# Linear attention and a selective scan in one kernel: a reordering around the start of the scan

## What was changed

The softplus of the first tile follows x_proj directly: its product (D0) goes ahead of the gate's product and of the first z product. In ScalarE's list the decays of unit 0 stand ahead of the evacuation of T0, and z tiles and the second tile's softplus follow a unit later. In VectorE's list the gate's copy and the second form of dt*u stand behind the first scan. B of unit 2 comes by transfer, not by TensorE and a copy of ScalarE, and the transfers' order is C before B. In the attention, the `columns` of layer 0 stand behind the scaling of the attention's product.

```diff
-        FIRST_Z_AT = (0, 2)
-        P_BEHIND = [[], [], [], [], [], [0], [1], [2, 3, 4, 5, 6, 7]]
+        FIRST_Z_AT, FIRST_D_AT = (1, 3), 2
+        P_BEHIND = [[], [], [], [], [], [0], [1, 2], [3, 4, 5, 6, 7]]
...
 # sync: transfers
-            later = [k for k in ON_DVE if k not in SPREAD]
-            for part, g in ([pg for i, k in enumerate(later) for pg in (("B", k), ("C", i))] + [("C", g) for g in range(len(later), NG)]
-                            + [("B", SPREAD[0])]):
+            later = ON_DVE[1:]
+            for part, g in ([pg for i, k in enumerate(later) for pg in (("C", i), ("B", k))] + [("C", g) for g in range(len(later), NG)]
+                            + [("B", 0)]):
...
 # tensor
+            pe.wait_ge(*is_evacuated("P"))
+            run("D0", [0])
+
+            pe.wait_ge(S["conv_tap"], 3 * CT)
+            for t in range(TT):
+                mm = pe.transpose(bT_bank[:, t * XP:(t + 1) * XP], xd[0:XP, t * P:(t + 1) * P], ident[0:XP, 0:XP])
+            mm.then_inc(S["bT_mm"], 1)
+            for n in range(NU):
+                row = ident[0:XP, R + n:R + n + 1].to_broadcast([XP, P])
+                mm = pe.matmul(spread_rows[:, n, :], row, xd[0:XP, :], start=True, stop=True)
+            mm.then_inc(S["b_mm"], 1)
             pe.wait_ge(S["gate_done"], 1)
             for m in range(DT):
                 mm = pe.matmul(gate_bank[:, m * P:(m + 1) * P], gatev[:, m:m + 1].to_broadcast([P, P]), ident[:, :], start=True, stop=True)
             mm.then_inc(S["gate_mm"], 1)
-            pe.wait_ge(S["winz_in"], 16)
-            run("Z0", [0])
-            pe.wait_ge(*is_evacuated("P"))
-            run("D0", [0])
...
-            spread_b(0)
...
-            spread_b(1)
             run("T0", [0])
...
                     if u == 0:
-                        run("Z0", range(1, DT))
+                        pe.wait_ge(S["winz_in"], 16)
+                        run("Z0", range(DT))
                         run("D1", [0])
                         run("Z1", range(DT))
...
-                    if k == T_AT and c + 1 < CT:
+                    if k == T_AT + (c == 0) and c + 1 < CT:
                         run(f"T{c + 1}", [0])
...
 # scalar
-            for part in (0, 2, 3):
-                softplus(0, part)
+            softplus(0, 0)
             act.wait_ge(S["bT_mm"], 1)
             act.wait_ge(S["zeros_made"], 2)
...
             act.activation(b_turned[:, :].rearrange("p (t n) -> p t n", t=TT), turned, ACT.Identity).then_inc(S["bT_sb"], 1)
-            act.activation(b_bc[:, to:to + NU, :], spread_rows[1], ACT.Identity).then_inc(S["spread_copied"], 1)
-            evacuate("T0", dtuT[:, 0, :])
+            for part in (2, 3):
+                softplus(0, part)
...
                     e.then_inc(S["a_ready"], 1)
+                    if u == 0:
+                        evacuate("T0", dtuT[:, 0, :])
...
-                    if c == 0 and 1 <= k < 5:
-                        softplus(1, k - 1)
+                    if c == 0 and FIRST_D_AT <= k < FIRST_D_AT + 4:
+                        softplus(1, k - FIRST_D_AT)
...
 # vector
-            dve.wait_ge(S["emb_done"], 2 * DT)
-            columns(embv, embv[:, 0:DT], embv[:, DT:], scale0, shift0, "b_emb", "ln2_w", "ln2_b", 0)
-
             dve.wait_ge(S["att_mm"], 1)
...
                 dve.tensor_tensor(att[rows, :, s * DH:(s + 1) * DH], pa[rows, :, s * DH:(s + 1) * DH], rk, ALU.mult).then_inc(S["att_sb"], 1)
+
+            dve.wait_ge(S["emb_done"], 2 * DT)
+            columns(embv, embv[:, 0:DT], embv[:, DT:], scale0, shift0, "b_emb", "ln2_w", "ln2_b", 0)
...
-            dve.wait_ge(S["gate_mm"], 1)
-            dve.tensor_copy(gate_bc, gate_bank).then_inc(S["gate_sb"], 1)
...
             times_b(0)
-            make_dtu(0)
...
-                    if coming <= LAST and made < coming and coming // UN <= (u + 1) // UN:
+                    if u and coming <= LAST and made < coming and coming // UN <= (u + 1) // UN:
...
+                    if u == 0:
+                        dve.wait_ge(S["gate_mm"], 1)
+                        dve.tensor_copy(gate_bc, gate_bank).then_inc(S["gate_sb"], 1)
+                        make_dtu(0)
...
 # gpsimd
-                    if c + 1 < CT and k == ADD_DT_AT + (c == 0):
+                    if c + 1 < CT and k == (ADD_DT_AT if c else FIRST_D_AT + 3):
                         add_dt(c + 1)
-                    if c + 1 < CT and k == COPY_DTU_AT:
+                    if c + 1 < CT and k == (COPY_DTU_AT if c else FIRST_D_AT + 3):
                         copy_dtu(c + 1)
```

More of the change, by code:

```diff
@@ L149, in build @@
         slot = [bankA[:, 0:NU, :], bankA[:, NU:2 * NU, :]]
-        SPREAD = [k for k in ON_DVE if k <= 2][:2]
-        spread_rows = [slot[1], slot[0]]
+        spread_rows, bT_bank = slot[1], bankA[:, 0, :]
         ybank, gate_bank, dtu = bankB[:, 0, :], bankB[:, 1, :], bankB[:, 1, :]
@@ L170, in build @@
             "wo_mm", "x1_done", "xh_done", "xhT_mm", "xmT_done", "in_mm", "conv_a", "conv_tap", "u_done",
-            "zeros_made", "spread_copied", "a_ready", "bx_done", "scanned", "hc_done", "hc_last", "reduced", "y_raw", "y_done", "first_dt_mm", "first_dt_read", "dtu_done", "dt_abs", "sp_step", "dt_done",
+            "zeros_made", "a_ready", "bx_done", "scanned", "hc_done", "hc_last", "reduced", "y_raw", "y_done", "first_dt_mm", "first_dt_read", "dtu_done", "dt_abs", "sp_step", "dt_done",
             "wq_hi", "wq_lo", "wv_hi", "wv_lo", "winx_hi", "winx_lo", "xnT_hi", "xnT_lo", "xmT_hi", "xmT_lo",
@@ L693, in _ @@
             act.preload_act_table_set("natural_log_exp_and_others")
-            for part in (0, 2, 3):
-                softplus(0, part)
+            softplus(0, 0)
             act.wait_ge(S["bT_mm"], 1)
             act.wait_ge(S["zeros_made"], 2)
-            turned = gate_bank[:, 0:TT * XP].rearrange("p (t x) -> p t x", t=TT)[:, :, R:R + N]
+            turned = bT_bank[:, 0:TT * XP].rearrange("p (t x) -> p t x", t=TT)[:, :, R:R + N]
             act.activation(b_turned[:, :].rearrange("p (t n) -> p t n", t=TT), turned, ACT.Identity).then_inc(S["bT_sb"], 1)
-            act.wait_ge(S["b_mm"], 2)
-            act.wait_ge(S["ada_done"], 2 * DT)
-            to = NU * ON_DVE.index(SPREAD[1])
-            act.activation(b_bc[:, to:to + NU, :], spread_rows[1], ACT.Identity).then_inc(S["spread_copied"], 1)
-            evacuate("T0", dtuT[:, 0, :])
+            for part in (2, 3):
+                softplus(0, part)
             for c in range(CT):
@@ L719, in _ @@
                         else:
-                            act.wait_ge(S["spread_copied"], 1)
+                            act.wait_ge(S["bT_sb"], 1)
                         if u < SLOTS or not on_dve(u - SLOTS):
@@ L907, in _ @@
             dve.tensor_copy(xd[0:XP, :], bank_of("P")[0:XP, :]).then_inc(is_evacuated("P")[0], 1)
-            dve.wait_ge(S["gate_mm"], 1)
-            dve.tensor_copy(gate_bc, gate_bank).then_inc(S["gate_sb"], 1)
             def make_dtu(c):
                 dve.wait_ge(S["dt_done"], c + 1)
-                if c == 0:
-                    dve.wait_ge(S["bT_sb"], 1)
+                if c:
+                    dve.wait_ge(S["bx_done"], c * ND)
                 else:
-                    dve.wait_ge(S["bx_done"], c * ND)
+                    dve.wait_ge(S["gate_sb"], 1)
                 dve.tensor_tensor(dtu, dt[:, c % DTS, :], uy[:, c, :], ALU.mult).then_inc(S["dtu_done"], 1)
@@ L927, in times_b @@
                     two = dtu_sb.rearrange("p (a t) -> p a t", a=1).to_broadcast([P, NU, T])
-                    dve.tensor_tensor(work[0], spread_rows[0], two, ALU.mult).then_inc(S["bx_done"], 1)
+                    dve.tensor_tensor(work[0], spread_rows, two, ALU.mult).then_inc(S["bx_done"], 1)
                     return
                 dve.wait_ge(S["dtu_done"], c + 1)
-                if u == SPREAD[1]:
-                    dve.wait_ge(S["spread_copied"], 1)
-                elif c == 0 or u == UN + SPREAD[0]:
+                if c == 0 or u == UN:
                     dve.wait_ge(b_in[k], 16)
@@ L1060, in _ @@
                 pool.tensor_tensor(b_diag[p], eye, rows_of_b, ALU.mult).then_inc(S["diag_made"], 1)
-            pool.wait_ge(S["gate_sb"], 1)
-            pool.wait_ge(S["wout_in"], 16)
             def add_dt(c):
@@ L1090, in _ @@
                     if k == FOLD_AT:
+                        if c == 0:
+                            pool.wait_ge(S["gate_sb"], 1)
+                            pool.wait_ge(S["wout_in"], 16)
                         pool.tensor_tensor(w_out[:, c, :], w_out[:, c, :], gate_bc, ALU.mult).then_inc(S["gate_folded"], 1)
-                    if c + 1 < CT and k == ADD_DT_AT + (c == 0):
+                    if c + 1 < CT and k == (ADD_DT_AT if c else FIRST_D_AT + 3):
                         add_dt(c + 1)
-                    if c + 1 < CT and k == COPY_DTU_AT:
+                    if c + 1 < CT and k == (COPY_DTU_AT if c else FIRST_D_AT + 3):
                         copy_dtu(c + 1)
```

## The computation

```python
# layer 0
xn = ln(x); q = softmax(heads(xn @ Wq + bq), channels); k = softmax(heads(xn @ Wk + bk + maskbias), tokens)
v = (xn @ Wv + bv) * mask
att = einsum('bnhd,bnhl->bhdl', k, v); y = einsum('bnhd,bhdl->bnhl', q, att)
scale, shift = split(silu(emb) @ W_emb + b_emb)
x = x + silu(ln(y) * (1 + scale) + shift) @ W_out + b_out
# layer 1
shift, scale, gate = split(silu(c) @ ada_w.T + ada_b)
xn = ln(x) * (1 + scale) + shift
x_in, z = split(xn @ in_proj_w.T)
u = silu(causal_conv4(x_in)); dt_r, B, C = split(u @ x_proj_w.T)      # x_proj
dt = softplus(dt_r @ dt_proj_w.T + dt_proj_b); A = -exp(A_log)
h = h * exp(dt * A) + (dt * u) * B        # for each of 512 tokens, 1024 channels x 16 states
y = sum_n(h * C) + u * D
out = x + gate * ((y * silu(z)) @ out_proj_w.T)
```

## The kernel as it stood

| what | value |
|---|---|
| time, median of 3 runs | 377.42 us (376.08 to 378.44) |
| profiled execution | 378.9 us, span 377.0 us |
| spans of the 8 cores | 371.2 to 377.0 us |
| busy: TensorE / VectorE / ScalarE / GpSimd | 83% / 86% / 49% / 62% |
| VectorE's copy of x_proj's result ends | 135.90 us |
| first scan | 146.21 to 148.50 us |
| last scan ends | 352.30 us |

### Profiler output for the unedited kernel

The page is one execution under the profiler, slowest core; times in us unless marked ns, Lnnn a source line. Parts: engine busy times, 40 slices in busy tenths (PEclk is TensorE's granted clock), DMA queues, the critical chain, the costliest instruction groups (busy, mean ns, idle before and its releaser), DMA issues.

```text
span 377.0 us, 4184 instructions; the slowest of 8 cores (371.2 to 377.0 us)
## 1 busy us (share of the span) xinstructions
PE 312.2 (83%) x1490; PEld 231.6 (61%) x1490; DVE 322.4 (86%) x331; ACT 185.6 (49%) x349; POOL 235.2 (62%) x135
## 2 busy tenths in 40 slices
PE   5999997789989998775975777968959949929896
PEld 2788887644877644364674565647637727727652
DVE  4789948698769536799999999998999999999996
ACT  2734947152045243753765835686585445443420
POOL 2397339303000007678898998997989889879760
PEclk9988888588868888866898987996997987988999
DMA  7999987800000167930000000000000000000003
GB/s 200 322 338 318 320 273 254 260 0 0 3 0 2 43 238 230 283 161 1 0 2 0 0 3 0 0 0 2 0 2 1 0 0 2 0 1 2 0 0 113
DMA packets 6198, 31.78 MB, mean 84 GB/s; under 512 B 705, under 2 KB 833, under 8 KB 4130
## 3 DMA queue, kind: packets, MB, share of 16 engines
q1 hardware_dynamic: 6032, 31.39, 26.1%
q10 hardware_dynamic: 146, 0.13, 0.2%
HBM read 30.40 MB, written 1.11 MB: 84 GB/s over the span
## 4 chain that ended last, share of the span: by engine, by line
DVE 21%; PE 16%; issue 13%; ACT 4%; DVEq 0%
DVE arena L989 13%; PE bankA L529 5%; DVE arena L937 5%; PE bankB L544 4%; PE bankB L456 3%; PE bankB L516 2%; ACT bankA L729 1%; PE bankB L453 1%; DVE arena L943 1%; DVE bankB L918 1%; ACT L752 1%; ACT decay L729 1%; ACT arena L752 1%; DVE arena L949 1%; PE bankA L547 0%
## 5 line engine op out<-in xcount | busy, mean ns | idle before, releaser
L1089 POOL TENSOR_TENSOR arena<-arena 128x1024 f32<-128x1024 f32 x63 | 151.5, 2406 | 33.1 <-DVE arena L989 33.0
L989 DVE TENSOR_TENSOR_SCAN arena<-bankA,arena 128x1024 f32<-128x1024 f32 x48 | 109.3, 2280 | 0.8 <-ACT bankA L729 0.8
L729 ACT ACTIVATE bankA<-arena,neg_a 128x511 f32<-128x511 f32 x96 | 62.1, 679 | 71.6 <-DVE arena L989 71.5
L529 PE MATMUL bankA<-arena 128*128 128x128 f32 x256 | 45.3, 350 | 34.3 <-DVE arena L989 24.1
L544 PEld LDWEIGHTS bankB<-ident,arena 128*128 128x128 f32 x496 | 61.8, 151 | 17.3 <-issue 8.7
L544 PE MATMUL bankB<-ident,arena 128*128 128x128 f32 x496 | 68.1, 287 | 4.5 <-ACT arena L738 4.5
L529 PEld LDWEIGHTS bankA<-arena 128*128 128x128 f32 x256 | 42.6, 258 | 43.6 <-issue 26.8
L937 DVE TENSOR_TENSOR arena<-bankB,arena 128x1024 f32<-128x1024 f32 x47 | 56.7, 1207 | 0.8
L989 DVE TENSOR_TENSOR_SCAN arena<-decay,bankA 128x1024 f32<-128x1024 f32 x16 | 36.5, 2282 | 9.7 <-issue 5.2
L456 PE MATMUL bankB<-arena,w_inz 128*128 128x512 f32 x64 | 31.9, 625 | 0.0
L1060 POOL TENSOR_TENSOR arena<-ident,b_turned 128x1024 f32<-128x1024 f32 x2 | 4.7, 2346 | 42.2 <-ACT b_turned L701 42.2
(11 more groups left out here) (160 smaller groups left out, 511.3 us busy)
## 6 DMA issues: line engine op xcount, KB each, us to landing
arena<-bc_d SPq DMA_DIRECT2D x13, 512.0 KB, 15.1
arena<-in_w_emb SPq DMA_DIRECT2D x4, 1024.0 KB, 21.0
arena<-in_w_ada SPq DMA_DIRECT2D x4, 1024.0 KB, 28.5
w_inx<-in_w_inx SPq DMA_DIRECT2D x1, 2048.0 KB, 13.4
arena<-in_w_gate SPq DMA_DIRECT2D x1, 2048.0 KB, 8.7
w_inz<-in_w_inz SPq DMA_DIRECT2D x1, 2048.0 KB, 17.2
arena<-in_w_out SPq DMA_DIRECT2D x1, 2048.0 KB, 8.4
arena<-in_x SPq DMA_DIRECT2D x4, 256.0 KB, 5.9
```

The source lines that it names most:

```text
L529: mm = pe.matmul(slot[u % SLOTS][:, n, t * P:(t + 1) * P], dtuT[:, c % 2, t * P:(t + 1) * P], b_diag[p][:, t, n, :], start=True, stop=True)
L729: e = act.activation(decay_of[:, n, 1:T], dt[:, c % DTS, 1:T], ACT.Exp, scale=neg_a[:, s:s + 1])
L989: dve.tensor_tensor_scan(flat(work[u % WR]), flat(decay_of), flat(put_in), 0.0, ALU.mult, ALU.add).then_inc(S["scanned"], 1)
L1089: pool.tensor_tensor(work[u % WR], work[u % WR], c_bc[:, NU * k:NU * (k + 1), :], ALU.mult).then_inc(S["hc_done"], 1)
```

## Measured

Run time went down by 1.1%.

The changed kernel took 379.53 us in the median of 20 executions (371.40 to 382.23), the kernel before 377.48 us (374.68 to 391.73). The compared ratio is 0.989 (95% interval 0.985 to 0.993). It goes the other way than the medians because it leaves out most of the executions in which some cores run at a lower TensorE clock: of the changed kernel's 20 it keeps the 3 with no such core (371.40, 371.93, 375.62 us), while an execution of the kernel before with all eight cores at the lower clock, like the profiled one (378.9 us), passes.

The account below looks back on a forecast made before the run. The prediction took VectorE to bound the kernel once the scans run. From 377.4 us it took 3.0 for the attention and 0.4 for the scan start, giving 374.0 us, range 370.0 to 377.0.

Parts of the forecast that it names:

- VectorE waits for GpSimd's operation in flight when both its inputs lie in SBUF: Attention columns and scan start: a VectorE operation with both inputs in SBUF waits for GpSimd's current one; 2.26 us for four elements.
- the attention gives 3.0 us: Attention: scaling starts near 63.9 instead of 67.61, columns hold first statistics until about 68.1; some 3.0 of 3.7 us remain.
- the second scan keeps its distance from x_proj's result, gaining 0 to 1 us: Scan start: 3.90 us of VectorE idle time could go, but waits for GpSimd leave scan two gaining 0 to 1 us.
- what is won before the second scan lasts to the end: Scans: VectorE bounds the kernel once they run, so time won before the second scan should last to the end.
- The way to the other side: Attention's gain lost, first transferred B late, both dt*u wait for GpSimd, about 1.5 us each: 380 us; no own chance.
- one wait for each diagonal: Scan start: GpSimd's two diagonals (4.66 us) run beside the dt sum and dt*u, whose waits eat the lead.

## Review

### Why the prediction came near in time and was mostly wrong in reason

**The time.** I forecast 374.0 us, a gain of 3.4 us; 0.989 times 377.4 us is 373.3 us. The agreement is mostly chance. The main cause of the measured ratio is TensorE's clock, which differed between cores and executions, not the order of work. On a chip where span and clock of each core were recorded for both kernels, the changed kernel took 366.7 us on cores at the higher clock (0.88 and over in the mean), the kernel before 366.6 us; at the lower clock 375.4 against 374.5 us. Executions with no core at the lower clock took 372.2 and 372.6 us with the change, and 372.8 us in the mean of six without. The clock is worth 8 us; the whole change between nothing and a loss of 0.9 us for a core in the mean, which is within the scatter. For the slowest of the eight cores, which is the metric, the loss is larger: in executions with at least one core at the lower clock the median was 379.6 us (8 of them) against 377.5 us (25). The ratio of 0.989 is made of three executions of 371 to 376 us with no lower core (mean 373.0) against executions of before in which, as far as is known, lower cores occur (all eight in the profiled one); the median over all 20 executions went the other way, 377.48 to 379.53 us. That most executions of before behind this ratio had lower cores is inferred from their times, as their clocks were not recorded: 19 of the 20 took 376.1 us or more, and the six without a lower core on the other chip took 370.4 to 375.0 us.

**That VectorE waits for GpSimd's operation in flight when both its inputs lie in SBUF: right.** With the change the sum that ends the softplus (the dt sum) took 1.21 us and the first dt*u 2.20 us beside GpSimd's making of the two diagonal matrices of B; with the diagonals put behind them each took 0.69 us. The Trainium skill, page SBUF — State Buffer, section Who interferes with whom, states that a VectorE instruction with two SBUF inputs contends with a GpSimd instruction that reads SBUF, and this agrees with the 2.20 against 0.69 us.

**That the attention gives 3.0 us: wrong, the step that failed.** The change puts the four tiny column operations of the first normalisation behind VectorE's scaling of the attention's product. The forecast said that, waiting once for GpSimd, they would hold the first statistics of y only to about 68.1 us and that the earlier scaling (67.61 to about 63.9) would mostly stay. Two things were missed. First, the profile's slowest core was one of three unlucky ones: from ScalarE's first copy of the input projection's weights, which starts four subtractions on GpSimd, to the first normalised y it took 17.4 us there, with three of the four column operations waiting (2.31, 2.26 and 2.19 us), but 11.2 us on four of the eight cores, where the columns were through within 0.3 us of the end of the attention's product. Second, behind the scaling the columns fell among those subtractions on all 24 profiled cores of the changed kernel and of the kernel with this part alone, and waited at least twice: 63.92 to 68.86 us on one core, where two of the four took 2.37 and 2.27 us instead of 0.15. With this part alone the stretch took 12.7 to 14.1 us on cores at the lower clock (mean 13.5), against 14.0 us in the mean before, and TensorE started the output product only 0.9 us earlier. That was lost again behind it: up to the input projection it took 20.4 us, not 19.1. On the core of the changed kernel that I read, TensorE idled for 3.3 us ahead of y's transposition (68.66 to 72.00), the granted clock was 0.67 from 68 to 76 us, and the first output product took 6.08 us; it took 4.46 us on five of the eight cores of before, where TensorE had idled less than a microsecond at that place, and 5.78 to 6.53 us on the other three. On the slowest core of before the low clock had come earlier: TensorE idled 4.7 us ahead of the product for y, which then took 6.30 us, where it took 4.53 us with the change. So the scaling, coming sooner, moved the slow stretch from one product to the next rather than removing it. The kernel with this part alone took 367.0 us against 366.6 on cores at the higher clock, and 375.0 against 374.5 at the lower, where 3 us less had been forecast. With the columns yet further back, behind the third of y's four statistics, the stretch took 11.5 us and the mean core 374.2 us, against 376.3 us with them behind the scaling (and B ahead of C in the transfers). So part of the gain exists, at another place; the slowest core did not show it (381.22 against 381.14 us in the median).

**That the second scan keeps its distance from x_proj's result, gaining 0 to 1 us: mis-sized.** It came 15.6 us after VectorE's copy of that result instead of 17.2, a gain of 1.6 us. I expected one wait for each diagonal to eat the whole lead. The diagonals started 1.24 us ahead of the dt sum, so the first wait cost only 0.5 us (1.21 against 0.69), the second 1.5 us.

**That what is won before the second scan lasts to the end: wrong.** From the second to the last scan the changed kernel took 211.6 us where it was 209.8 us at the lower clock. I saw two places. Unit 2's B by transfer put one more broadcast ahead of the others, and VectorE waited for a B on 12 of 24 cores, up to 3.4 us, where it had waited on none of 16; when the first scan was brought another 2 us forward by putting off the diagonals, it waited on all eight, up to 6.5 us. The other is TensorE: the gaps ahead of the scans whose input TensorE makes (from the end of one scan to the start of the next) came to 7.2 us from the second tile on, in the mean of before's cores, and to 9.2 us on the changed kernel's lower cores. This goes with the reordered start and not with the attention's part: on lower cores the gaps were 7.6 us with the attention's part alone, and 8.8 to 9.6 us in the four other kernels with the new start. The largest single share is ahead of the first such scan of the second tile, 0.6 us before and 1.3 us after. The granted clock from 190 to 220 us was 0.89 to 0.94 on the cores of before and 0.83 to 0.89 on the changed kernel's lower ones. Which of the moved instructions does it is open.

**The way to the other side** named a late transfer of B and both dt*u behind GpSimd. Both came, and so did its third part, that the attention's gain is lost; but the second scan was still 1.6 us earlier behind the copy, so in the mean of cores they took back the gain and no more. The median of all 20 executions, 379.53 us, is close to the 380 us of that rival, but it is not sorted by the clock of the cores.

### What to carry to other kernels

Read a waiting time on all cores before pricing it: the slowest core of one execution can be the one where a race came out badly, and an order that removes its wait may remove the good draws of the others. Small VectorE operations with both inputs in SBUF can cost the rest of whatever GpSimd operation they meet (2.2 to 2.4 us instead of 0.15 here), so they belong where GpSimd is idle, not merely behind the urgent one. Before a ratio of a percent is believed, compare cores at like TensorE clock.

### What the runs showed of the hardware

- The granted clock ahead of the scans was 0.81 or 1.00 by core, from the same instructions, and moved the span by 8 us. It went by pairs of neighbouring cores (0 and 1, 2 and 3, and so on): in the 92 executions with recorded clocks and at least one core at the lower clock (17 of them with all eight), all 368 pairs agreed, while the four cores of a die did not agree in 85 of 184 cases. The Trainium skill, page TensorE: Matmul & The Clock Gate, section Seeing it yourself, describes a peak-current limiter that takes a whole die to 13/16 (0.81) of the clock. The value agrees with the 0.81 here; the extent doesn't, and the measurement decides.
- Storing x_proj's 64 KB of B and C took 1.6 to 2.8 us to land on 16 cores with the start of before, and 1.7 to 4.7 us on 48 with the new one. What lengthens it wasn't tried.
